# Later stages of a four-layer graph network: first tiles of an aggregation made in the product ahead, weights spread over chunks, low parts on VectorE

## The edit

The first tiles of an aggregation are made in the last blocks of the product ahead: four or five for a GAT (all of the ring begun, four finished), five for a GCN. The weights are no longer all taken in chunk 0: each of the six pieces has a step of its own over the chunks, its load is issued at a step of its own, and its low part is made by VectorE (`weight_piece`) and no longer by GpSimd. The chunks are unrolled on VectorE, ScalarE and SyncE. On TensorE the turning of a finished chunk comes at step 5 or 6 of the next chunk and no longer at 8, and the wait for a low tile of a GCN stands inside the pass that uses it. In a product without scores ScalarE turns the last chunk after block 1 and no longer before block 0. Some numbers of PSUM banks and the place of the row of sums change with that. The diff, cut to its core; the third `product` is TensorE's, the second VectorE's, the first ScalarE's:

```diff
@@ -63,9 +63,12 @@
 ZEROED = 16 * (T // 2)
 FIRST_ROWS = 2
 W1T_STEPS = 2 * KD
-SPLIT_AT = 2
 SUMS_AT = 2
-TURN_AT = 8
+TURN_AT = {"gat": 5, "gcn": 6}
+MADE = {"gat": RING - 1, "gcn": RING}
+ALONG_STEPS = {"gat": (5, 7, 9, 12, 22, 32), "gcn": (4, 6, 9, 19, 29, 39)}
+ACROSS_STEPS = {"gat": (5, 7, 9, 18, 20, 27), "gcn": (4, 6, 8, 10, 12, 14)}
+LOAD_AT, LOAD_LATER = 4, 5
 SUM_BANKS, SUM_W = 4, D + 2
 MASK_PARTS = ((0, 2), (2, 5), (5, T))
...
@@ -447,9 +451,21 @@
             before = sum(MAX_FIRST[u] for u in range(t) if u in MAX_FIRST)
             return [before + k for k in range(MAX_FIRST.get(t, 0))]
 
-        def in_chunk_0(following):
-
-            return following is not None and following[0] != "L0_W2"
+        def pieces_at(steps, following):
+
+            if following is None or following[0] == "L0_W2":
+                return {}
+            return {step: k for k, step in enumerate(steps)}
+
+        def loads_at(steps, following):
+
+            if following is None or following[0] == "L0_W2":
+                return {}
+            return {LOAD_AT: (0, 1), **{steps[k - 2] + LOAD_LATER: (k,) for k in range(2, KD)}}
+
+        def to_make(then, t):
+
+            return t - RING if then[0] == "gcn" and RING <= t < T else None
 
         def graph_blocks(eng, block):
 
...
@@ -733,16 +753,19 @@
                                  ).then_inc(c_ld[s % RING], 16)
                     hook(s)
...
-                    if in_chunk_0(following) and 0 <= s - SPLIT_AT < weights_of(*following)[0]:
-                        piece(n, *following, s - SPLIT_AT)
-                return hook
+            def load_weights(n, loads, following, c, s):
+                for k in loads.get(c * T + s, ()):
+                    piece(n, *following, k)
...
-                    counts(n, c, 1, BW, c * BW, lambda s: residual(c) if s == 8 else None)
...
+                    load_weights(n, loads, following, c, s)
+                    if c and s == 8:
+                        residual(c)
+
+                for c in range(NC2):
+                    counts(n, c, 1, BW, c * BW, lambda s: hook(c, s))
 
...
@@ -804,11 +833,6 @@
                 for r in range(2):
                     pool.dma_start(y_dram[0][r], zeros[:]).then_inc(stored[r], 16)
 
-            def piece(n, name, hd, k):
-                pool.wait_ge(w_high, 2 * n["wp"] + k + 1)
-                nc.gpsimd.tensor_tensor(w_place(1, name, k), ws[:, k % 2, :], w_place(0, name, k).bitcast(F32),
-                                        ALU.subtract).then_inc(w_low, 1)
-
             def product_sum(before, n, hd):
...
-            def product(n, kb, width, beside, scale, hd, rest):
+            def count_high(n, c, s, width):
+                act.wait_ge(c_ld[s % RING], 16 * (2 * (n["chunks"] + c) + s // RING + 1))
+                act.wait_ge(tile_used, n["tile"] + c * T + s + 1)
+                nc.scalar.activation(p_hi[:, s % RING, 0:width], c_in[:, s % RING, 0:width], ACT.Copy).then_inc(p_high, 1)
...
+            def product(n, kb, width, beside, scale, then, rest):
                 input_begun(act, n)
...
+                first_rest, later_rest = rest
...
                 def started():
-                    if rest is not None:
-                        rest()
+                    first_rest()
                     if beside == "scores":
+                        later_rest()
                         score_rows(n, 2, srow)
                     if scale is not None:
                         act.wait_ge(dinv_ready, 1)
...
+                def beside_(t):
+                    if t == 1:
+                        if beside != "scores":
+                            later_rest()
+                        input_whole(act, n)
+                    if beside == "degree" and t == 5:
+                        row(x_row, 128, n, 0, (0, 1, 2))
...
+                    if beside == "scores" and t == 7:
+                        for s in range(MADE["gat"]):
+                            exp(n, s, then[1])
+                    if beside == "scores" and t == 8:
+                        for s in range(MADE["gat"]):
+                            high(n, s, then[1])
+                    if to_make(then, t) is not None:
+                        count_high(n, 0, t - RING, then[1])
+
+                def last():
+                    if beside == "scores":
+                        exp(n, RING - 1, then[1])
+                    else:
+                        count_high(n, 0, RING - 1, then[1])
+                    finish(T - 1, 1)
+
+                blocks_by_one(lambda t, r: split_block(n, kb, t, r), finish, started, lambda t: beside_(t) if t < T - 1 else None, last=last)
...
@@ -1268,21 +1302,23 @@
...
+                def hook(c, s):
+                    if c and s == chunk_ends(kind) + 2:
+                        deviation(c - 1)
+                    if c and s == T:
+                        turn(c - 1, 4 * ((c - 1) % 2))
+                    if s < T and c * T + s in pieces:
+                        piece(n, *following, pieces[c * T + s])
+
+                for c in range(NC2):
+                    tiles(n, c, kind, BW, lambda s: hook(c, s), made=0 if c or layer == 0 else MADE[kind])
+
+                rest = lambda: deviation(NC2 - 1), lambda: turn(NC2 - 1, 0)
                 if following is not None:
                     return rest
-                rest()
+                rest[0]()
 
             def none(*_):
                 pass
...
+            def weight_piece(n, name, hd, k, junk=r_row):
+                if vectors_of(name, hd) is not None:
+                    piece(n, name, hd, k, junk)
+                dve.wait_ge(w_high, 2 * n["wp"] + k + 1)
+                nc.vector.tensor_tensor(w_place(1, name, k), ws[:, k % 2, :], w_place(0, name, k).bitcast(F32),
+                                        ALU.subtract).then_inc(w_low, 1)
+
...
+            def product(n, kb, width, beside, scale, then, rest):
                 input_begun(dve, n)
...
+                def beside_(t):
+                    if beside == "scores":
+                        if t < T // 2:
+                            for r in range(2):
+                                masked_max(n, t, r)
+                        if t == T // 2 - 1:
+                            columns(dict(n, mp=n["mp"] + T // 2, step=n["step"] + 2))
+                        if t == 7:
+                            dve.wait_ge(row_ready, n["rows"] + 3)
+                            for s in range(MADE["gat"]):
+                                larger(n, s, then[1])
+                        if t == 8:
+                            for s in range(MADE["gat"]):
+                                count(n, s, then[1])
+                    if to_make(then, t) is not None:
+                        count_low(n, 0, t - RING, then[1])
+
+                def last():
+                    if beside == "scores":
+                        larger(n, RING - 1, then[1])
+                        for s in range(MADE["gat"]):
+                            low(n, s, then[1])
+                    else:
+                        count_low(n, 0, RING - 1, then[1])
+                    finish(T - 1, 1)
+
+                blocks_by_one(lambda t, r: split_block(n, kb, t, r), finish, started, lambda t: beside_(t) if t < T - 1 else None, last=last)
 
             def columns(n):
...
@@ -2235,8 +2296,9 @@
                     t0 = n["tile"] + c * T
                     for s in range(T):
                         pe.wait_ge(p_high, t0 + s + 1)
-                        pe.wait_ge(p_low, t0 + s + 1 + RING)
-                        if first and fb == KH and s >= T - 2:
+                        if kind == "gat":
+                            pe.wait_ge(p_low, t0 + s + 1 + RING)
+                        if first and s >= T - 2:
                             pe.wait_ge(gemm_act, n["q"] + s - T + 3)
...
@@ -2282,10 +2348,12 @@
                                 last = products(f, PASSES[2:3], False, s == T - 1)
                             if s == T - 1:
                                 last.then_inc(agg_mm, 1)
+                            if s == T - 1 and kind == "gat" and fb == KD and f == 2:
+                                row_of_sums(c)
                         if s == T - 1:
                             pe.wait_ge(agg_mm, n["f1"] + c * fb + fb)
...
@@ -2193,21 +2252,23 @@
                     for r in range(2):
                         one(n["q"] + 2 * i + r, r)
 
-                def x_mm():
+                with_rest = rest is not None and beside != "scores"
+                if with_rest:
+                    pair(0)
+                    rest()
+                with pe.Fori(1 if with_rest else 0, 3) as i:
+                    pair(i)
+                if beside == "scores":
                     pe.wait_ge(xy_ready, n["xy"] + 1)
                     row(n, 1, lambda t: xcol[:, t:t + 1], P, (0, 1, 2))
-
-                def y_mm():
-                    row(n, 2, lambda t: ycol[:, t:t + 1], P, (0, 1, 2))
-
```

(120 more changed lines are left out.)

140 lines of the change are left out of this document (54 added, 86 removed).

## What the kernel has to compute

```python
def gat(x, src, dst, W, a_s, a_d, b):
    h = x @ W
    e = leaky_relu((h @ a_s)[src] + (h @ a_d)[dst], 0.2)
    e = exp(e - segment_max(e, dst)[dst])
    alpha = e / segment_sum(e, dst)[dst]
    return segment_sum(alpha[:, None] * h[src], dst) + b

def gcn(x, src, dst, W, b):
    h = x @ W
    norm = dinv[src] * dinv[dst]          # dinv = 1 / sqrt(degree)
    return segment_sum(h[src] * norm[:, None], dst) + b

x = layernorm(x + layer(x))               # four times, layers 0 to 3
```

## Baseline

| what | value |
|---|---|
| three executions | 2046.35, 2048.82, 2053.62 us; median 2048.82 us |
| profiled execution | 2043.68 us, its span 2041.9 us |
| mean granted TensorE clock | 0.963 of full speed |
| TensorE matmul busy | 1850.8 us (91%) |
| VectorE busy | 1272.6 us (62%) |
| ScalarE busy | 775.9 us (38%) |
| GpSimd busy | 374.7 us (18%) |

### Its profile

One profiled execution on the slowest core, in us unless ns is written; L12 is line 12 of the kernel. 1 busy time (PEld: TensorE's weight loads), 2 busy tenths in 40 slices (PEclk: granted clock), 3 DMA queues, 4 the chain that ended last, 5 costly groups with the idle time before them and its releaser, 6 DMA issues. The chain is left out here.

```text
span 2041.9 us, 32762 instructions
## 1 busy us (share of the span) xinstructions
PE 1850.8 (91%) x9905; PEld 1691.2 (83%) x9905; DVE 1272.6 (62%) x2242; ACT 775.9 (38%) x1487; POOL 374.7 (18%) x337
## 2 busy tenths in 40 slices
PE   7999989999999999997988888978999888999986
PEld 5885789978988888986888886978979888989985
DVE  6876577669577767957773464557524875243345
ACT  1434245445444544633442222233312443233221
POOL 1000033114104312403111122024200311020012
PEclk9999899999999999998999899988999999999998
DMA  3653112711541261123222033121002222021032
GB/s 93 162 151 102 61 31 69 151 39 39 113 111 34 71 146 42 51 104 103 87 71 85 27 107 101 56 62 42 27 14 79 86 82 81 0 71 40 2 100 92
DMA packets 105470, 152.47 MB, mean 75 GB/s; under 512 B 46373, under 2 KB 69065, under 8 KB 104587
## 3 DMA queue, kind: packets, MB, share of 16 engines
q1 hardware_dynamic: 96875, 119.61, 19.6%
q0 software_dynamic: 8480, 31.49, 7.1%
HBM read 113.34 MB, written 37.74 MB: 74 GB/s over the span
## 5 line engine op out<-in xcount | busy, mean ns | idle before, releaser
L2245 PE MATMUL ps<-p_hi,h_hi 125*128 125x418 f32 x840 | 286.0, 369 | 50.9 <-ACT p_hi L1193 17.8
L2245 PE MATMUL ps<-p_hi,h_lo 125*128 125x418 f32 x840 | 278.2, 360 | 0.0
L2312 PE MATMUL ps<-h_hi,p_hi 125*125 125x384 f32 (+1 forms) x800 | 204.2, 358 | 59.1 <-DVE p_lo L1733 51.9
L2245 PE MATMUL ps<-p_lo,h_hi 125*128 125x418 f32 x660 | 237.2, 359 | 0.0
L2187 PE MATMUL ps<-w_hi,ys_hi 128*125 128x384 f32 x600 | 207.6, 346 | 18.2 <-ACT ys_hi L1055 9.1
L2245 PEld LDWEIGHTS ps<-p_hi,h_hi 125*128 125x128 f32 x840 | 162.5, 194 | 69.2 <-DVE p_lo L1733 17.9
L2312 PEld LDWEIGHTS ps<-h_hi,p_hi 125*125 125x125 f32 x800 | 146.8, 195 | 76.2 <-DVE p_lo L1733 43.2
L1182 ACT ACTIVATE tb<-tb,s 125x418 f32<-125x418 f32 (+1 forms) x234 | 134.4, 583 | 197.3 <-DVE tb L1719 197.1
L2187 PE MATMUL ps<-w_lo,ys_hi 128*125 128x384 f32 x600 | 206.6, 344 | 0.0
L2187 PE MATMUL ps<-w_hi,ys_lo 128*125 128x384 f32 x600 | 205.8, 343 | 0.0
L845 POOL TENSOR_TENSOR acc<-acc,tb 125x418 f32<-125x418 f32 x135 | 165.3, 1224 | 204.6 <-DVE tb L1726 196.7
(11 more groups left out here) (199 smaller groups left out, 3495.6 us busy)
## 6 DMA issues: line engine op xcount, KB each, us to landing
c_in<-counts_dram SPq DMA_DIRECT2D x180, 102.1 KB
mask_in<-masks_dram SPq DMA_DIRECT2D x60, 305.2 KB
ws<-in_L_gnn_W_dram SPq DMA_DIRECT2D x46, 384.0 KB, 3.2
c_in<-counts_dram SPq DMA_DIRECT2D x200, 61.0 KB
heads_dram<-add POOLq DMA_DIRECT2D x30, 375.0 KB, 5.8
y_dram<-ev POOLq DMA_DIRECT2D x30, 375.0 KB, 4.5
ev<-y_dram SPq DMA_DIRECT2D x30, 375.0 KB
ev<-in_x_dram SPq DMA_DIRECT2D x20, 375.0 KB
```

The lines of the kernel that those rows point to most:

```text
L2245: last = pe.matmul(ps[:, first_bank(fb, c) + f, 0:TW], h_view((h_hi, h_lo)[a], width)[:, s, f * 128:(f + 1) * 128], (p_hi, p_lo)[b][:, s % ...
L2312: last = pe.matmul(ps[:P, bank + 2 * r + j, 0:w], (p_hi, p_lo)[a][:, s % RING, r * P:(r + 1) * P], h_view((h_hi, h_lo)[b], D)[:, s, j * HA ...
```

## A guess before measuring

The prediction took TensorE to bound the later stages, so its idle time and clock could be won: 2049 less 47 us of idle time and 14 us of clock gives 1988 us, between 1955 and 2022 us.

## Measured

New time over old: 0.9491, so faster.

The changed kernel took 1944.39 us in the median (1941.78 to 1946.64), the kernel before beside it 2047.59 us: a ratio of 0.9491, with a 95% interval of 0.9465 to 0.9517, so 103 us less. The profiled execution took 1946.49 us, its span 1944.5 us.

The account below looks back on a forecast made before the run.

Parts of the forecast that it names:

- TensorE bounds the later stages, and its idle time is on the path: Later stages: TensorE busy 91% of the span, no other engine above 62%; 76.3 us of waits counted on the path in full.
- The cause of the waits for low tiles: Aggregations along rows, 51.9 us of waits: weights all in chunk 0, where waits cluster and GpSimd's subtraction slows VectorE's dot product.
- The two stretches that it read: Stretches of 22 and 55 us with 16.65 and 40.37 us of matmul, clock at 0.81 and 0.84, VectorE busy 15.62 and 44.43.
- Two thirds of 70 us of idle time: TensorE from 900 us on: 76.3 us of waits, some of which stay, so about 47 us won.
- The three kinds of waits that it counted: TensorE from 900 us on: low tiles along rows 51.9 us, high tiles across 15.3 us, a product's split input 9.1 us.
- The clock, 14 us: Matmuls at full clock: 10 us less in two stretches (13.5 and 33.9 us), plus 4 us from shorter stretches of that kind.
- ScalarE's order in the products, 9 us: Products: two TensorE waits of 4.5 us, from ScalarE turning the last chunk before emptying the first block, go with the order reversed.
- The tiles made ahead: Start of an aggregation: they take the wait there, 7.2 us at its longest; layer 0's first wait of 6.0 us stays.
- GpSimd beside VectorE: Chunk 0: VectorE's dot product took 2.58 us beside GpSimd's subtraction and 0.94 us between two of them.
- 30 subtractions on VectorE, 28 us: Weight subtractions moved to VectorE: about 28 us at 0.94 us each, on an engine with room in most places.
- The strongest way to the other side: VectorE becomes the limit, 28 us land on the path, only 9 and perhaps 8 us gained: near 2060 us; slower 0.05.

## Review

### Why the prediction named the right direction and too small a gain

The prediction said 1988 us, in a range of 1955 to 2022 us: 47 us of idle time and 14 us of clock. Measured were 1944.4 us, so 103 us gained, below the range. In the later stages TensorE's idle time fell by 64.9 us (121.5 to 56.6) and its matmuls took 38.3 us less at the higher clock (969.4 to 931.1). Both terms were too small, the idle time by 18 us and the clock by 24 us. Two steps failed: one part of the change, TensorE's sooner turn of a finished chunk, had no price at all, and the clock was priced from two stretches alone.

The main cause of the gain, as its largest part, is the order in which a finished chunk is turned: TensorE transposes it for the next product, and ScalarE copies it out. With both turns put back the changed kernel took 1981.53 us for 1944.39, so they are worth 37.1 us. TensorE's turn at step 5 or 6 of the next chunk in place of 8 makes 22.9 us of it (1967.28 us with this alone put back; 25.8 us, from 2048.36 to 2022.55, with it alone in the kernel before). ScalarE's order in the products makes the other 14.2 us. The weights come next with 28.1 us: 17.7 us for their place (1962.07 us in consecutive steps of chunk 0) and some 10.4 us for taking the subtraction from GpSimd (1972.49 us with both undone). The tiles made ahead are worth some 16 us (1960.17 us without, the median of three). The sum is 81 of 103 us. By the ratios to the kernel before, measured beside each, the three parts are 40, 30 and 21 us, so each is known to some 5 us, and 13 to 22 us weren't taken apart: the wait for a low tile that moved into its pass, the unrolled loops, the row of sums and the effect of the parts on each other. Of these the first can't be much in the last convolution, which has neither weights nor turns: its stage became 3.0 us shorter (101.9 to 98.9).

Point by point:

- **TensorE bounds the later stages, and its idle time is on the path.** This held: it was busy for 969.4 of 1090.9 us before and for 931.1 of 987.7 us after. That its idle time and its matmuls together make up the gain follows from how they are cut, and shows no more than that.
- **The cause of the waits for low tiles: this step failed.** The prediction put the gathering of waits down to the weights in chunk 0 and gave the sooner turn on TensorE no price at all. The two stretches that it read lie in the convolution of layer 1 and the attention across of layer 2, and there the weights were a cause: with their place and GpSimd's subtraction put back, these stages went from 104.4 to 115.8 and from 128.9 to 145.3 us. In the attention stages along rows the waits came chunk by chunk from the turn. ScalarE waited 13.7 us in four times for it in layer 0, and its exponentials, VectorE's counts and TensorE's next matmul were late in a row. With the turn alone moved, those stages of the kernel before went from 132.6 and 132.4 to 120.0 us, with the weights untouched, and TensorE's wait for low tiles from 51.9 to 34.1 us in all. With the weights alone put back in the changed kernel, they stayed within 2 us. A wait of TensorE for VectorE's tile was read as VectorE being slow; the row that would have told was ScalarE's wait for TensorE, which the prediction didn't look at.
- **Two thirds of 70 us of idle time: mis-sized.** The three kinds of waits that it counted fell from 76.3 to 6.8 us, of which 5.7 us are the first wait of layer 0, which it had left out. Waits for high tiles along rows and at the scores grew, by 5.2 and 6.9 us, and others shrank; over all 64.9 us of idle time went, against 47. Of the 56.6 us that are left, 18.8 us lie behind the last matmul.
- **The clock, 14 us: mis-sized.** It was worked out from two stretches of 22 and 55 us, and measured 38.3 us over all later stages. Stages with gaps had the lower clock: the two products behind an attention along rows stood at a mean clock of 0.97 and 0.96 before and at 1.00 after, the attention across at 0.92 and 1.00. For each us of idle time that went, the clock gave 0.59 us more (38.3 / 64.9). The Trainium skill, Advanced Engine Details and Errata, section Clock Domains, has the array's clock gated to 1.2 GHz when idle; the trace agrees, in that the clock rose where the gaps went.
- **ScalarE's order in the products, 9 us.** The mechanism was right: TensorE's two waits of 4.5 us are gone. The price was too low, as putting it back costs 14.2 us: of the 6.7 us in the first of the two products 3.9 us are idle time (71.40 less 67.46), and the other 2.8 us are matmuls at a mean clock of 0.95 (67.46 against 64.67 us).
- **The tiles made ahead.** Right: the wait of 7.2 us at the start of the attention across is gone, and without these tiles it is back.
- **GpSimd beside VectorE.** Right as a cause. The dot products of layer 1, whose two inputs lie in SBUF, took 1586 ns in the mean before, 954 ns after, and 1531 ns with the subtraction back on GpSimd. The Trainium skill, SBUF — State Buffer, section Who interferes with whom, says that a VectorE instruction with two inputs in SBUF contends with a GpSimd instruction that reads SBUF; the trace agrees.
- **30 subtractions on VectorE, 28 us.** Their size was right: 30 of 956 ns, 28.7 us. The strongest way to the other side, that they land on the path, did not come: with them back on GpSimd the kernel was some 10 us longer and not shorter (1972.49 against 1962.07 us, the weights in consecutive steps of chunk 0 both times). VectorE's busy time in the later stages fell from 583.4 to 565.8 us all the same; its 24 dot products alone went from 40.1 to 26.5 us.

### What to carry to other kernels

When a matmul waits for a tile, follow the tile back through each engine that makes it before a cause is named: here the wait for VectorE began with ScalarE standing in front of TensorE's own later step. Look in the order of an engine that runs ahead for a step that waits for an engine behind it. Here it paid to move the step waited for from 8 to 5 or 6; still sooner steps weren't tried. Gaps of TensorE are to be priced with the clock behind them, stage by stage, and not from a few stretches.

### What the runs showed of the hardware that was not expected

The clock was worth more than half of the idle time itself: 38.3 us for 64.9 us of idle time that went, though no single wait of TensorE for a tile of those stages was longer than 7.2 us. The share is no constant: it was 0.26 in the product behind the attention along rows of layer 0 (matmuls 66.67 to 64.67 us, idle time 7.83 to 0.03 us) and 1.03 in the convolution of layer 1 (103.72 to 96.88 us, 14.18 to 7.52 us). VectorE's two-input dot product still varies where GpSimd sums tiles beside it: its mean is 954 ns in layer 1 and 1262 ns in the attention across of layer 2 after the change.
